# Turned probabilities in a ring of 51 blocks, and the side work of a unit at other steps

## The edit

The ring of the turned halves grows from 34 to 51 blocks, and that of the split halves stays at 34; both are laid out over all steps of all pairs. The values stay four steps behind (LAG is 4). In a unit the projection moves from step 4 to step 3, the turning of the queries from step 8 to step 6 (both of unit j + 2), and the turning out of unit j - 2 from step 0 to step 5. The work on weights moves one step ahead each. The rows of the value map are kept in float32 for all pairs and split only in the last pair. To make room, `w_f` shares the memory of `wo_T`, the order of the tensors changes, and after the attention SyncE waits for the last six turning DMAs before it loads the feed-forward weights.

```diff
-RING = 2 * (NT + 1)
+SPLIT_RING = 2 * (NT + 1)
+TURN_RING = 3 * (NT + 1)
...
     for j in range(UNITS):
-        side[6 * j].append(("turn_out", j - 2))
-        side[6 * j + LAG].append(("project", j + 2))
-        side[(6 * j + 8) % len(steps)].append(("turn_query", j + 2 - UNITS * ((6 * j + 8) // len(steps))))
-    side[6 * 5 + 5].append(("absorb", 0))
-    side[6 * 6 + 5].append(("turn_wo", 0))
-    side[6 * 7 + 3].append(("value_map", 0))
+        side[6 * j + 5].append(("turn_out", j - 2))
+        side[6 * j + 3].append(("project", j + 2))
+        side[(6 * j + 6) % len(steps)].append(("turn_query", j + 2 - UNITS * ((6 * j + 6) // len(steps))))
+    side[34].append(("absorb", 0))
+    side[40].append(("turn_wo", 0))
+    side[44].append(("value_map", 0))
...
+def ring(steps, size):
+
+    first, users, at = [], [], 0
+    for g in range(PAIRS * len(steps)):
+        nb = steps[g % len(steps)]["nb"]
+        first.append(at)
+        users.append([m for m in range(max(g - 3 * size // (NT + 1) - 2, 0), g)
+                      if first[m] < at + nb and at < first[m] + steps[m % len(steps)]["nb"]])
+        at = (at + nb) % size
+    return first, users
...
+    split_at, split_users = ring(steps, SPLIT_RING)
+    turned_at, turned_users = ring(steps, TURN_RING)
...
-        w_f = sb("w_f", [P, KT, 2, P], F32)
+        w_f = wo_T[:, :, :].rearrange("p k (t c) -> p k t c", t=2)
-        probT = sb("probT", [P, RING * 2, P], F16)
+        probT = sb("probT", [P, TURN_RING * 2, P], F16)
...
-                last = p * STEPS + max(steps[k]["users"])
-                if last >= 0:
-                    sp.wait_ge(s["valued"], last + 1)
-                sp.dma_start_transpose(probT[:, a:a + w, :], split_of(k, 2)).then_inc(s[f"turned{k % TURN_SEMS}"], 16)
+                if turned_users[g]:
+                    sp.wait_ge(s["valued"], max(turned_users[g]) + 1)
+                sp.dma_start_transpose(probT[:, a:a + w, :], split_of(g, 2)).then_inc(s[f"turned{g % TURN_SEMS}"], 16)
...
+            for g in range(PAIRS * STEPS - TURN_SEMS, PAIRS * STEPS):
+                sp.wait_ge(s[f"turned{g % TURN_SEMS}"], turned_in(g))
             sp.wait_ge(s["exped"], PAIRS * STEPS)
...
+            def split_map(q):
+
+                pool.wait_ge(s["gmap_sb"], q + 1)
+                chained(pool.tensor_tensor(gmap_hi[:, q, :], gmap_f[:, q, :], one[:, 0:1].to_broadcast([P, D]), ALU.mult))
+                pool.tensor_tensor(gmap_lo[:, q, :], gmap_f[:, q, :], gmap_hi[:, q, :].bitcast(F32),
+                                   ALU.subtract).then_inc(s["gmap_ok"], 1)
...
+                    if p == PAIRS - 1 and 6 * (UNITS - 2) <= k < 6 * (UNITS - 2) + PAIRS - 1:
+
+                        split_map(k - 6 * (UNITS - 2))
+            split_map(PAIRS - 1)
...
                         elif what == "turn_wo":
                             act.wait_ge(s["wo_turned"], p + 1)
+                            act.wait_ge(s["w_split"], min(p + 2, PAIRS))
```

More of the change, by code:

```diff
@@ L68, in plan_attention @@
                                   diagonal=b1 == tile + 1))
-    at = 0
     for st in steps:
-        st["at"] = at
         st["first"] = P if st["nb"] == 5 else 0
         st["groups"] = [(0, 3), (3, 2)] if st["nb"] == 5 else [(b, min(4, st["nb"] - b)) for b in range(0, st["nb"], 4)]
[L75 to L78, removed]
     side = [[] for _ in steps]
     for j in range(UNITS):
-        side[6 * j].append(("turn_out", j - 2))
-        side[6 * j + LAG].append(("project", j + 2))
-        side[(6 * j + 8) % len(steps)].append(("turn_query", j + 2 - UNITS * ((6 * j + 8) // len(steps))))
-    side[6 * 5 + 5].append(("absorb", 0))
-    side[6 * 6 + 5].append(("turn_wo", 0))
-    side[6 * 7 + 3].append(("value_map", 0))
+        side[6 * j + 5].append(("turn_out", j - 2))
[4 more added lines that the diff above has]
+    side[44].append(("value_map", 0))
     finish = [[] for _ in steps]
@@ L112, in build, with turned_in, split_of @@
     assert STEPS % SCORE_SLOTS == STEPS % PROB_SLOTS == STEPS % TURN_SEMS == 0
[L114 to L120, removed]
+    def turned_in(g):
+        return 16 * (g // TURN_SEMS + 1)
+    def split_of(g, part):
+        a, w = 2 * P * split_at[g], P * steps[g % STEPS]["nb"]
         return prob16[:, a + w * (part % 2):a + w * (part % 2) + w * (1 + part // 2)]
@@ L145, in build @@
         out_T = kept("out_T", [P, PAIRS, S], F32)
-        gmap_hi = kept("gmap_hi", [P, PAIRS, D], F32R)
-        gmap_lo = kept("gmap_lo", [P, PAIRS, D], F32R)
+        gmap_f = kept("gmap_f", [P, PAIRS, D], F32)
         early = ExitStack()
@@ L153, in sb @@
             return early.enter_context(nc.sbuf_tensor(name, shape, dt))
+        xT_hi = sb("xT_hi", [P, KT, S], F32R)
+        xT_lo = sb("xT_lo", [P, KT, S], F32R)
+        wqn = sb("wqn", [P, 2, D], F32)
+        wqr = sb("wqr", [P, D], F32)
+        wkb = sb("wkb", [P, 2, C], F32)
+        w_hi = sb("w_hi", [P, KT, 2 * P], F32R)
+        w_lo = sb("w_lo", [P, KT, 2 * P], F32R)
+        qn = sb("qn", [P, 2, 2, 2, P], F32)
         ident16 = sb("ident16", [P, P], BF16)
@@ L160, in build @@
         wcol = sb("wcol", [P, 1], F32)
[L161 to L169, removed]
+        q_hi = sb("q_hi", [P, 2, 512], F32R)
+        q_lo = sb("q_lo", [P, 2, 512], F32R)
+        rope_t = sb("rope_t", [P, 4, 2, 2, ROPE // 2], F32)
         wvb = sb("wvb", [P, 2, P], F32)
@@ L172, in build @@
         wo_T = sb("wo_T", [P, 2, D], F32)
-        w_f = sb("w_f", [P, KT, 2, P], F32)
[L174 to L180, removed]
+        w_f = wo_T[:, :, :].rearrange("p k (t c) -> p k t c", t=2)
+        kT_hi = sb("kT_hi", [P, S], F32R)
+        kT_lo = sb("kT_lo", [P, S], F32R)
         prob = sb("prob", [P, PROB_SLOTS, 1024], F32)
-        prob16 = sb("prob16", [P, RING * 2 * P], F16)
-        probT = sb("probT", [P, RING * 2, P], F16)
+        prob16 = sb("prob16", [P, SPLIT_RING * 2 * P], F16)
+        v_hi = sb("v_hi", [P, NT, C + 1], F16)
+        v_lo = sb("v_lo", [P, NT, C], F16)
+        probT = sb("probT", [P, TURN_RING * 2, P], F16)
         negmax = sb("negmax", [P, 2, 6], F32)
@@ L220, in sl @@
             return late.enter_context(nc.sbuf_tensor(name, shape, dt))
+        gmap_hi = sl("gmap_hi", [P, PAIRS, D], F32R)
+        gmap_lo = sl("gmap_lo", [P, PAIRS, D], F32R)
+        w_int = sl("w_int", [P, 4, HID], I32)
         sdown = sl("sdown", [P, D], F32)
+        x_res = sl("x_res", [P, 4, D], F32)
+        w_flt = sl("w_flt", [P, 4, HID], F32)
         sgate_half = sl("sgate_half", [P, HT], F32)
@@ L238, in build @@
         o_lo = sl("o_lo", [P, 4, 512], F32R)
[L239 to L242, removed]
         wg_hi = sl("wg_hi", [P, KT, HID], F32R)
@@ L246, in build @@
         wu_lo = sl("wu_lo", [P, KT, HID], F32R)
+        att_T = sl("att_T", [P, KT, 512], F32)
+        y1 = sl("y1", [P, 2 * 4, D], F32)
+        z = sl("z", [P, 4, D], F32)
         wd_hi = sl("wd_hi", [P, HT, D], F32R)
@@ L250, in build @@
         zT_lo = sl("zT_lo", [P, KT, 512], F32R)
-        with ExitStack() as passing:
-            w_int = passing.enter_context(nc.sbuf_tensor("w_int", [P, 4, HID], I32))
-            w_flt = passing.enter_context(nc.sbuf_tensor("w_flt", [P, 4, HID], F32))
         h_hi = sl("h_hi", [P, HT, 512], F32R)
-        tanh_g = sl("tanh_g", [P, 2, 512], F32)
-        gated = sl("gated", [P, 2, 512], F32)
+        h_lo = sl("h_lo", [P, HT, 512], F32R)
         h_f = sl("h_f", [P, 2, 512], F32)
-        h_lo = sl("h_lo", [P, HT, 512], F32R)
         result = sl("result", [P, 4, D], F32)
+        passed = w_int[:, :, :].bitcast(F32).rearrange("p a c -> p (a c)")
+        tanh_g = passed[:, 0:1024].rearrange("p (a c) -> p a c", a=2)
+        gated = passed[:, 1024:2048].rearrange("p (a c) -> p a c", a=2)
         late.close()
@@ L327, in turn @@
             def turn(p, k):
-                a, w = 2 * steps[k]["at"], 2 * steps[k]["nb"]
-                sp.wait_ge(s["split_lo"], p * STEPS + k + 1)
-                last = p * STEPS + max(steps[k]["users"])
-                if last >= 0:
-                    sp.wait_ge(s["valued"], last + 1)
-                sp.dma_start_transpose(probT[:, a:a + w, :], split_of(k, 2)).then_inc(s[f"turned{k % TURN_SEMS}"], 16)
+                g = p * STEPS + k
+                a, w = 2 * turned_at[g], 2 * steps[k]["nb"]
+                sp.wait_ge(s["split_lo"], g + 1)
+                if turned_users[g]:
+                    sp.wait_ge(s["valued"], max(turned_users[g]) + 1)
+                sp.dma_start_transpose(probT[:, a:a + w, :], split_of(g, 2)).then_inc(s[f"turned{g % TURN_SEMS}"], 16)
             for p in range(PAIRS):
@@ L727, in add_values @@
                     pe.wait_ge(s["raw_ok"], p * UNITS + st["unit"])
-                pe.wait_ge(s[f"turned{k % TURN_SEMS}"], turned_in(p, k))
-                nb, c0, hi = st["nb"], st["part"] * (C + 1), 2 * st["at"]
+                g = p * STEPS + k
+                pe.wait_ge(s[f"turned{g % TURN_SEMS}"], turned_in(g))
```

(10 more changed lines are left out.)

## The program it belongs to

```python
q = (x @ wq.T).reshape(B, S, 16, 192)            # x is layer-normed
q_nope, q_pe = q[..., :128], apply_rope(q[..., 128:])
kv = x @ wkv_a.T
kv_lat, k_pe = kv[..., :64], apply_rope(kv[..., 64:])
q_lat = einsum('bshd,hdc->bshc', q_nope, wkv_b_h[:, :128])
kv_cache = rmsnorm(kv_lat, kv_norm_w)
scores = (q_lat . kv_cache + q_pe . k_pe) * SCALE, causal
attn = softmax(scores)
out_lat = einsum('bsht,btc->bshc', attn, kv_cache)
out = einsum('bshc,hdc->bshd', out_lat, wkv_b_h[:, 128:])
attended = out.reshape(B, S, 2048) @ wo.T
x = x + layernorm(attended)
# feed-forward: down((silu(gate(z))) * up(z)), z = layernorm(x)
x = x + layernorm(ffn(layernorm(x)))
```

## Where the time went without the edit

| | |
|---|---|
| median of three runs | 1118.44 us |
| profiled execution | 1122.64 us |
| its span | 1120.8 us |
| TensorE matmuls busy | 994.6 us (89%) |
| VectorE busy | 896.5 us (80%) |
| ScalarE busy | 789.2 us (70%) |
| GpSimd busy | 577.9 us (52%) |
| share of the chain that ended last | PE 35%, DVE 33%, POOL 11%, DMA 11%, issue 5%, ACT 3% |
| turning DMAs | 384, median 4.2 us from issue to landing |

### Profiler output for the unedited kernel

The page is one execution under the profiler, slowest core; times in us unless marked ns, Lnnn a source line. Parts: engine busy times, 40 slices in busy tenths (PEclk is TensorE's granted clock), DMA queues, the critical chain, the costliest instruction groups (busy, mean ns, idle before and its releaser), DMA issues.

```text
span 1120.8 us, 28103 instructions
## 1 busy us (share of the span) xinstructions
PE 994.6 (89%) x10846; PEld 854.7 (76%) x10846; DVE 896.5 (80%) x1667; ACT 789.2 (70%) x1222; POOL 577.9 (52%) x974
## 2 busy tenths in 40 slices
PE   4588998999889989997999799979998997899996
PEld 3467886888778878876887688868887885677875
DVE  5567988788878888987898799878887996767565
ACT  1267887888878877886888788878887984333221
POOL 3524555455545555555555446545654542465532
PEclk7689999999999999999999999999999999999999
DMA  4049999999899999999999999999999997001100
GB/s 116 0 84 185 181 175 155 181 191 164 162 171 180 168 162 189 178 156 175 178 175 163 175 184 176 156 173 188 175 162 171 172 186 166 19 1 37 38 10 29
DMA packets 594194, 159.99 MB, mean 143 GB/s; under 512 B 580880, under 2 KB 593808, under 8 KB 594064
## 3 DMA queue, kind: packets, MB, share of 16 engines
q1 hardware_dynamic: 594064, 158.23, 81.2%
HBM read 13.47 MB, written 2.10 MB: 14 GB/s over the span
## 4 chain that ended last, share of the span: by engine, by line
PE 35%; DVE 33%; POOL 11%; DMA 11%; issue 5%; ACT 3%; SPq 1%; POOLq 0%; DVEq 0%; ACTq 0%
DVE prob L1293 12%; DMA probT<-prob 11%; DVE scores L1285 8%; PE scores L710 5%; DVE negmax L1288 5%; PE scores L712 4%; PE scores L711 4%; PE scores L626 3%; PE latent L733 2%; PE scores L627 2%; PE scores L628 2%; PE shared L626 2%; PE shared L627 2%; PE shared L628 2%; DVE q_lo L1273 2%
## 5 line engine op out<-in xcount | busy, mean ns | idle before, releaser
L1293 DVE TENSOR_TENSOR prob<-prob 128x640 f16<-128x640 f32 (+7 forms) x384 | 369.7, 963 | 1.7 <-ACT prob L968 1.5
L1019 ACT ACTIVATE prob<-scores,negmax 128x640 f32<-128x640 f32 (+7 forms) x384 | 330.2, 860 | 12.0 <-DVE negmax L1285 6.4
L968 ACT ACTIVATE prob<-prob 128x640 f16<-128x640 f32 (+7 forms) x384 | 309.0, 805 | 11.9 <-ACT prob L1019 0.4
L710 PE MATMUL scores<-kT_hi,q_hi 128*128 128x512 f32 (+2 forms) x688 | 275.5, 400 | 16.0 <-DVE q_lo L1273 12.6
L733 PE MATMUL latent<-v_hi,probT 128*128 128x65 f16 x2176 | 244.7, 197 | 48.0 <-DMA probT<-prob 47.3
L1285 DVE CUSTOM_DVE_ANT_0 scores<-scores,mask 128x640 f32<-128x640 f32 (+7 forms) x256 | 219.4, 857 | 72.7 <-PE scores L712 72.0
L733 PEld LDWEIGHTS latent<-v_hi,probT 128*128 128x128 f16 x2176 | 197.5, 97 | 101.7 <-DMA probT<-prob 63.9
L711 PE MATMUL scores<-kT_lo,q_hi 128*128 128x512 f32 (+2 forms) x688 | 242.2, 352 | 0.0
L712 PE MATMUL scores<-kT_hi,q_lo 128*128 128x512 f32 (+2 forms) x688 | 242.1, 352 | 0.0
L734 PE MATMUL latent<-v_lo,probT 128*128 128x64 f16 x2176 | 241.2, 193 | 0.0
L735 PE MATMUL latent<-v_hi,probT 128*128 128x65 f16 x2176 | 239.9, 193 | 0.0
(11 more groups left out here) (189 smaller groups left out, 1899.7 us busy)
## 6 DMA issues: line engine op xcount, KB each, us to landing
probT<-prob SPq DMA_TRANSPOSE x384, 4.2
out_T<-L_attn_x SPq DMA_DIRECT2D x4, 512.0 KB, 4.0
wqn<-L_attn_wq SPq DMA_DIRECT2D x8, 256.0 KB, 3.7
wo_sb<-L_attn_wo SPq DMA_DIRECT2D x16, 128.0 KB, 3.5
x_res<-L_attn_x SPq DMA_DIRECT2D x4, 512.0 KB, 3.8
out<-result SPq DMA_DIRECT2D x8, 256.0 KB, 2.1
wqr<-L_attn_wq SPq DMA_DIRECT2D x16, 64.0 KB, 3.5
w_int<-L_ffn_wq_down SPq DMA_DIRECT2D x2, 352.0 KB, 3.7
```

Source lines behind the costliest of these rows:

```text
L710: pe.matmul(dst, qh, kh, start=True, stop=False)
L968: return act.activation(dst, src, ACT.Copy, **kw)
L1019: act.activation(prob[:, k % PROB_SLOTS, 0:w], scores[:, k % SCORE_SLOTS, st["first"]:st["first"] + w], ACT.Exp, bias=negmax[:, r, part:pa ...
L1293: dve.tensor_tensor(split_of(k, 1), prob[:, k % PROB_SLOTS, 0:w], split_of(k, 0), ALU.subtract)\
```

## Measured

New time over old: 0.9548, so faster.

The kernel after takes 1069.03 us (median of four runs, 1067.32 to 1071.14) against 1119.33 us for the kernel before in the same rounds; the ratio is 0.9548, with a 95% interval of 0.9519 to 0.9576. The profiled execution has a span of 1065.5 us, against 1120.8 us.

What follows compares the result with a forecast made beforehand. Attention was taken as held by a loop of several engines, none full. 1118.4 - 10 - 10 + 6 + 2 = 1106.4 us, stated as 1108 us since other engines may take gains back; 1089 to 1126 in 8 of 10 cases.

Steps and rivals of the forecast that it cites:

- no engine is full: Attention, 850 us: held by a loop of several engines; TensorE's matmuls busy 774.55 us, VectorE 726.20, ScalarE 696.40.
- The bigger ring: Turned halves in attention: alone brings nothing, as SyncE's queue waits only for VectorE's low halves, 308.1 us.
- Queries turned four steps ahead of their first score instead of two: TensorE in attention: most of 13.6 us of waits for the queries' low half should go, 10 us gained.
- The projection as a filler of the DMA wait: TensorE ahead of a unit's last values: projection fills a quarter of 41.3 us of DMA waits, 10 us gained.
- ScalarE held back because projection and sums now meet in one step: ScalarE in each unit: its waits of 41.8 and 21.0 us meet, delaying the halves behind them; 6 us charged.
- The side work as a whole: Moved side work in attention: gains of 10 us for queries and 10 for projection, less 6 us on ScalarE.
- what this costs the rope: GpSimd, rope ahead of the scaling: the 8.4 us wait keeps about the same slack, three steps instead of four.
- The later weight loads: Feed-forward part: weight loads start up to one DMA landing (4.2 us) later; 2 us charged.

## Looking back

### Why the prediction was wrong

The prediction said 1108 us with a range of 1089 to 1126, and the kernel took 1069. It named the direction and missed the size by 39 us.

**The step that failed: the turning DMAs were given no speed of their own.** The sum had terms for the moved side work and for a later load, and none for the new order of the tensors in memory. TensorE's wait for the turning DMAs was put down to the order of the work, of which the moved projection was to fill a quarter. It also said that no engine is full, naming TensorE, VectorE and ScalarE; the row with their busy times in the attention of the kernel before also gave the 16 DMA engines a share of 1.02, where TensorE had 0.91.

**Main cause of the measured time: the address of the DMA's source.** The change reordered the tensors, and the float16 halves that the transposing DMAs read moved from 32 bytes past a multiple of 256 to a multiple of 256. With gaps of 256 bytes in all put into the otherwise unchanged kernel before, so that only this start became aligned, it took 1082.6 us instead of 1120.4, a gain of 38 us; with the start of the kernel after shifted by 32 bytes it took 1106.0 us instead of 1069.0, a loss of 37 us. The packets of the queue took 5.87 and 5.90 us per MB with the source 32 bytes late, 5.24 and 5.30 with the aligned one. In the kernel before, the gaps alone brought the median from issue to landing from 4.2 to 3.7 us and TensorE's waits for it, over 700 us, from 37.4 to 10.6 us.

The Trainium skill, DMA: Bandwidth & Descriptors, section "How a descriptor splits into AXI transactions", says that a transaction must start at a 256-byte boundary, so that a piece that starts elsewhere is fetched from the boundary below and takes more beats of 32 bytes. One turned row is 128 float16, 256 bytes: by that account 8 beats where aligned and 8 + 1 = 9 where it starts 32 bytes late, an estimated 1.125 times. The traces agree in size: 119.29 MB in 464596 packets are 257 bytes a packet, and 5.87 / 5.24 = 1.12, 5.90 / 5.30 = 1.11. Only these two offsets were run.

**Without the address the forecast would have come close, by luck.** The rest of the change is worth about 14 us: 1120.4 to 1106.0 us with the source 32 bytes late in both kernels, 1082.6 to 1069.0 us with it aligned in both. The prediction's terms add up to 12 us, but they are not the terms that the runs show, as follows.

**The bigger ring brings nothing: right.** With 34 blocks again in the kernel after it took 1069.2 us, the same. The reason given held too: SyncE's queue waited only for VectorE's low halves.

**Queries turned four steps ahead of their first score instead of two, a gain of 10 us: right in kind.** TensorE waited 9.5 + 4.1 us for their low halves before and not at all after. No run moved this piece alone, so its worth in time is not shown.

**The projection as a filler of the DMA wait, 10 us: wrong.** With the source aligned and the side work at its old steps in the kernel after, TensorE waited 7.7 us for the DMA, and with the new steps 19.2 us; with the source 32 bytes late it waited 37.4 us in the kernel before and 44.9 us in the kernel after. In both pairs the wait is longer with the side work moved.

**ScalarE held back because projection and sums now meet in one step, a charge of 6 us: not borne out.** From the old side steps to the new, at aligned source, ScalarE's waits for sums rose from 3.0 to 40.0 us, but those for projections (38.7 us) vanished and those for turned-out results fell from 15.7 to 3.9 us, so that the three together fell from 57.4 to 43.9 us. VectorE's waits for scores fell from 55.6 + 11.8 to 46.4 + 3.0 us. That the merging of two waits is what brings this is likely but not shown, as no run isolates it.

**The side work as a whole** was credited with 14 us (10 + 10 - 6). With only its steps put back in the kernel after, it took 1089.4 us against 1069.0, so it is worth 20 us there. The three moves are not independent. With the turning out alone at its new step the kernel took 1085.0 us, and with the projection alone at its new step 1302.9 us, since GpSimd then does its rope ahead of the scaling of the results. TensorE, which still turned them out at the old step, waited 105.5 us for them in 42 units, and its matmuls ran at a granted clock of 0.936 against 0.987. The prediction noted that the rope would run ahead of the scaling, but asked only what this costs the rope; the turning out, which has to move with it, had no term in the sum.

**The later weight loads, a charge of 2 us:** SyncE waited 1.6 us for the last turning DMA, so the wait was sized well; what it costs the whole kernel was not measured.

What stays open: the kernel before with its source aligned (1082.6 us) is 7 us faster than the kernel after with its side steps put back (1089.4 us). The ring, the late splitting of the value map, the shared memory of two weight tensors and the places of the other tensors lie between the two, and no run separates them at the old side steps. Nor was the destination of the DMAs, 32 bytes past a multiple of 256 in all of these kernels, tried aligned.

### What to carry to other kernels

Before pricing a change that adds, removes or reorders tensors, work out where each source of a many-row DMA starts; here 32 bytes were worth 3.4% of the whole kernel, and gaps of 256 bytes in all bring that without any other change. Read the share of the DMA engines beside those of the compute engines, and compare their packets' time per MB between kernels: it tells a slower transfer from a later one. And work that several engines do in a fixed order moves as a set: ask of each engine that works in the order of its program what now stands ahead of what, since a projection one step earlier cost over 200 us when its partner stayed.

### What was not expected of the hardware

A transposing DMA between two places of SBUF, with packets of 256 bytes, takes 11 to 12% more packet time per MB when its source starts 32 bytes past a multiple of 256 (5.87 against 5.24 us per MB, 5.90 against 5.30). The engines' own instructions on the same tensor show no such difference: with the gaps alone put into the kernel before, VectorE's subtraction that writes the low halves took a mean of 965 ns late and 969 ns aligned, and ScalarE's copy of the high halves 804 and 805 ns.
